# New issue orders for the four engines of a two-layer attention and expert kernel, with the first table load of ScalarE moved ahead of its first copy

### Which function is being tuned?

```python
def attention(q, ctx, tau, delta, Wq, bq, Wk, bk, Wv, bv, Wo, bo):      # 16 heads of 8
    q, k, v = heads(q @ Wq.T + bq), heads(ctx @ Wk.T + bk), heads(ctx @ Wv.T + bv)
    s = einsum('blhe,bshe->bhls', q, k) * tau + delta
    a = softmax(s / sqrt(8))
    return merge(einsum('bhls,bshd->blhd', a, v)) @ Wo.T + bo
def experts_0(x):                     # top 2 of 8, the gates a softmax over the two
    h = relu(einsum('td,edf->etf', x, W1) + b1)       # 8 experts, 128 -> 512
    return weighted_sum(gates, einsum('etf,efd->etd', h, W2) + b2)
def experts_1(x): ...                 # the same with gelu; softmax over 8, top 2, renormalised
x = x + attention_0(layernorm(x), ctx, tau, delta)
x = x + experts_0(layernorm(x))
x = x + attention_1(layernorm(x), ctx, tau, delta)
x = x + experts_1(layernorm(x))
```

### Which lines change?

No operation of the computation changes, only places in lists.

- ScalarE: a one-column exponential on a scratch column (`load_table(ACT.Exp, 2)`), which needs only a constant, becomes the first instruction; before, such a one (`ACT.Exp, 0`) stood fifth. The program has no explicit table loads; they are put in where a function needs another table. The list asks for Gelu with `load_table(ACT.Gelu, 1)` ahead of `router_exponential(1)` of layer 0, where before it stood behind the exponentials of layer 1, batch 0.
- TensorE: `xT1:0,0` stands ahead of `key0:0`, and `value:0` behind the queries. The fills are 15 + 6 + 3 ahead of the first scores (before 18 + 2), and 2 + 5 + 1 + 5 + 2 later (before 3 + 4 + 4 + 1). `O` and `D` pieces of batch 1 in layer 0 stand together, where `H` and `Y` stood between them.
- VectorE and the experts: other places, and 10 `hidden_units` of layer 0 on VectorE, where 13 were.

```diff
 
-fill:18,3,0 fill:2,6,1 key0:0 xT1:0,0 value:0 q:0,0,0 q:0,0,1 key0:1 fA:0 fA:1 fT:0 fBq:0 fT:1 fB:0,0 fB:0,1 fB:1,0 fS:0,0 fS:0,1
-fS:0,2 fS:0,3 fS:1,0 xT1:0,1 fS:1,1 fS:1,2 fS:1,3 key1:0 q:0,1,0 fill:3,5,2 wo:0,0 fill:4,5,3 value:1 A:0,1 xT2:0,0 fill:4,6,4
-H:0,0,0,0 lg:0,0 H:0,0,0,1 fill:1,7,5 H:0,0,1,0 mT:0,1,1 mT:0,1,0 Y:0,0,0,0 Y:0,0,0,1 H:0,0,5,0 H:0,0,5,1 B:0,1,0 H:0,0,2,0
-H:0,0,1,1 Y:0,0,1,0 O:0,1,0 O:0,1,1 D:0,1,0 D:0,1,1 H:0,0,3,0 Y:0,0,1,1 H:0,0,3,1 D:0,1,2 H:0,0,4,0 D:0,1,3 Y:0,0,3,0 O:0,1,2
-H:0,0,2,1 O:0,1,3 Y:0,0,3,1 Y:0,0,2,0 H:0,0,4,1 wo:0,1 Y:0,0,2,1 H:0,0,7,0 Y:0,0,5,0 H:0,0,7,1 Y:0,0,4,0 Y:0,0,5,1 H:0,0,6,0 xT2:0,1
-H:0,0,6,1 Y:0,0,4,1 gT:0,0 H:0,1,0,0 lg:0,1 gb:0,0 Y:0,0,7,0 Y:0,0,7,1 Y:0,0,6,0 Y:0,0,6,1 H:0,1,1,0 Y:0,1,0,0 H:0,1,0,1 Y:0,1,1,0
...
+fill:15,3,0 fill:6,7,1 xT1:0,0 key0:0 q:0,0,0 q:0,0,1 fill:3,4,2 value:0 key0:1 fA:0 fA:1 fBq:0 fT:0 fT:1 fB:0,0 fB:0,1 fB:1,0
+fS:0,0 fS:0,1 fS:0,2 fS:0,3 fS:1,0 fS:1,1 fS:1,2 fS:1,3 xT1:0,1 key1:0 q:0,1,0 fill:2,5,3 wo:0,0 fill:5,5,4 value:1 fill:1,5,5 A:0,1
+xT2:0,0 fill:5,5,6 H:0,0,0,0 H:0,0,0,1 lg:0,0 fill:2,7,7 H:0,0,3,0 mT:0,1,1 mT:0,1,0 Y:0,0,0,0 H:0,0,1,0 B:0,1,0 H:0,0,5,0 Y:0,0,0,1
+H:0,0,5,1 H:0,0,2,0 D:0,1,0 D:0,1,1 O:0,1,0 D:0,1,2 O:0,1,1 D:0,1,3 O:0,1,2 O:0,1,3 H:0,0,1,1 H:0,0,4,0 Y:0,0,1,0 wo:0,1 H:0,0,2,1
+Y:0,0,1,1 H:0,0,6,0 Y:0,0,2,0 H:0,0,4,1 Y:0,0,2,1 gT:0,0 H:0,0,7,0 xT2:0,1 H:0,0,3,1 Y:0,0,4,0 lg:0,1 Y:0,0,4,1 Y:0,0,3,0 Y:0,0,3,1
+H:0,1,0,0 gb:0,0 H:0,0,6,1 Y:0,0,5,0 Y:0,0,5,1 Y:0,0,6,0 H:0,0,7,1 Y:0,0,6,1 Y:0,0,7,0 H:0,1,2,0 Y:0,0,7,1 H:0,1,0,1 H:0,1,1,0
...
@@ block.scalar @@
             act.wait_ge(pool_step, 2)
-            turned(0, 0); keys(0); first_query(0); first_query(2); keys(1); load_table(ACT.Exp, 0); first_maxima_turned()
+            load_table(ACT.Exp, 2); turned(0, 0); keys(0); first_query(0); first_query(2); keys(1); first_maxima_turned()
             first_exponential(0, 0); first_exponential(0, 2); first_exponential(1, 0); first_exponential(1, 2); turned(0, 1)
-            queries(0, 1); late_keys(); stream(0, 0); hidden_units(0, 0, 0, 0); hidden_units(0, 0, 0, 1); router_exponential(0)
-            hidden_units(0, 0, 5, 1); exponential(0, 1, 0); exponential(0, 1, 1); exponential(0, 1, 2); exponential(0, 1, 3)
-            hidden_units(0, 0, 3, 0); hidden_units(0, 0, 3, 1); hidden_units(0, 0, 2, 1); hidden_units(0, 0, 7, 0); stream(0, 1)
-            turned_gates(0, 0); hidden_units(0, 0, 6, 1); router_exponential(1); hidden_units(0, 1, 1, 0)
-            hidden_units(0, 1, 0, 1); hidden_units(0, 1, 5, 0); hidden_units(0, 1, 2, 0); hidden_units(0, 1, 3, 0)
-            hidden_units(0, 1, 4, 0); turned_gates(0, 1); hidden_units(0, 1, 4, 1); hidden_units(0, 1, 7, 0)
-            hidden_units(0, 1, 3, 1); exponential(1, 0, 0); exponential(1, 0, 1); exponential(1, 0, 2); exponential(1, 0, 3)
-            hidden_units(0, 1, 7, 1); load_table(ACT.Gelu, 1); hidden_units(0, 1, 6, 1); stream(1, 0); hidden_units(1, 0, 0, 0)
...
+            queries(0, 1); late_keys(); stream(0, 0); hidden_units(0, 0, 0, 0); hidden_units(0, 0, 3, 0)
+            hidden_units(0, 0, 0, 1); exponential(0, 1, 0); exponential(0, 1, 1); exponential(0, 1, 2); exponential(0, 1, 3)
+            router_exponential(0); hidden_units(0, 0, 1, 1); hidden_units(0, 0, 4, 0); hidden_units(0, 0, 2, 1)
+            hidden_units(0, 0, 6, 0); hidden_units(0, 0, 4, 1); turned_gates(0, 0); stream(0, 1); hidden_units(0, 0, 3, 1)
+            load_table(ACT.Gelu, 1); router_exponential(1); hidden_units(0, 0, 6, 1); hidden_units(0, 0, 7, 1)
+            hidden_units(0, 1, 2, 0); hidden_units(0, 1, 0, 1); hidden_units(0, 1, 1, 0); hidden_units(0, 1, 1, 1)
+            hidden_units(0, 1, 4, 0); hidden_units(0, 1, 4, 1); hidden_units(0, 1, 5, 1); hidden_units(0, 1, 2, 1)
+            hidden_units(0, 1, 3, 0); turned_gates(0, 1); exponential(1, 0, 0); exponential(1, 0, 1); exponential(1, 0, 2)
+            exponential(1, 0, 3); load_table(ACT.Gelu, 3); hidden_units(0, 1, 6, 0); hidden_units(0, 1, 6, 1); stream(1, 0)
...
@@ block.vector @@
-            statistics(0, 0, 0); query_scales(1); query_scales(0); aggregate(0, 0, 0); guard_variance(0, 0, 0); query_biases(0)
-            query_biases(1); normalise(0, 0, 0); first_query(1); first_query(3); statistics(0, 0, 1); add_attention_bias(0, 0)
-            values(0); first_maxima(0); first_maxima(1); aggregate(0, 0, 1); first_queries_with_maxima()
-            guard_variance(0, 0, 1); normalise(0, 0, 1); first_denominators(0); first_denominators(1); softmax_end(0, 0)
-            add_attention_bias(0, 1); add_to_stream("wo", 0, 0); statistics(0, 1, 0); aggregate(0, 1, 0)
-            guard_variance(0, 1, 0); values(1); normalise(0, 1, 0); all_maxima(0, 1); router(0, 0, 0); router(1, 0, 0)
...
+            statistics(0, 0, 0); query_scales(0); aggregate(0, 0, 0); query_scales(1); guard_variance(0, 0, 0); query_biases(0)
+            normalise(0, 0, 0); query_biases(1); statistics(0, 0, 1); aggregate(0, 0, 1); first_query(1)
+            guard_variance(0, 0, 1); first_query(3); add_attention_bias(0, 0); values(0); first_maxima(0); first_maxima(1)
+            first_queries_with_maxima(); normalise(0, 0, 1); first_denominators(0); first_denominators(1); softmax_end(0, 0)
+            add_to_stream("wo", 0, 0); statistics(0, 1, 0); aggregate(0, 1, 0); guard_variance(0, 1, 0); normalise(0, 1, 0)
+            values(1); all_maxima(0, 1); router(0, 0, 0); router(1, 0, 0); add_attention_bias(0, 1); router(2, 0, 0)
...
```

More of the change, by code:

```diff
@@ L80 @@
-H:0,0,2,1 O:0,1,3 Y:0,0,3,1 Y:0,0,2,0 H:0,0,4,1 wo:0,1 Y:0,0,2,1 H:0,0,7,0 Y:0,0,5,0 H:0,0,7,1 Y:0,0,4,0 Y:0,0,5,1 H:0,0,6,0 xT2:0,1
-H:0,0,6,1 Y:0,0,4,1 gT:0,0 H:0,1,0,0 lg:0,1 gb:0,0 Y:0,0,7,0 Y:0,0,7,1 Y:0,0,6,0 Y:0,0,6,1 H:0,1,1,0 Y:0,1,0,0 H:0,1,0,1 Y:0,1,1,0
-H:0,1,5,0 H:0,1,1,1 xT1:1,0 Y:0,1,0,1 H:0,1,2,0 q:1,0,0 H:0,1,5,1 Y:0,1,1,1 H:0,1,3,0 A:1,0 H:0,1,4,0 H:0,1,4,1 gT:0,1 Y:0,1,2,0
-H:0,1,7,0 Y:0,1,3,0 H:0,1,3,1 mT:1,0,1 mT:1,0,0 H:0,1,6,0 H:0,1,2,1 B:1,0,0 Y:0,1,2,1 Y:0,1,3,1 H:0,1,7,1 O:1,0,0 D:1,0,0 O:1,0,1
@@ new lines @@
+H:0,1,0,0 gb:0,0 H:0,0,6,1 Y:0,0,5,0 Y:0,0,5,1 Y:0,0,6,0 H:0,0,7,1 Y:0,0,6,1 Y:0,0,7,0 H:0,1,2,0 Y:0,0,7,1 H:0,1,0,1 H:0,1,1,0
+Y:0,1,0,0 H:0,1,1,1 H:0,1,4,0 xT1:1,0 Y:0,1,0,1 H:0,1,4,1 q:1,0,0 H:0,1,5,0 Y:0,1,1,0 H:0,1,5,1 Y:0,1,1,1 A:1,0 H:0,1,2,1 gT:0,1
+H:0,1,3,0 Y:0,1,2,0 H:0,1,3,1 Y:0,1,2,1 H:0,1,7,0 mT:1,0,0 mT:1,0,1 Y:0,1,3,0 H:0,1,7,1 B:1,0,0 Y:0,1,4,0 Y:0,1,3,1 Y:0,1,4,1
+O:1,0,0 D:1,0,0 D:1,0,1 O:1,0,1 D:1,0,2 D:1,0,3 O:1,0,2 O:1,0,3 H:0,1,6,0 Y:0,1,5,0 gb:0,1 wo:1,0 Y:0,1,5,1 H:0,1,6,1 Y:0,1,6,0
@@ new lines @@
+Y:0,1,7,0 Y:0,1,7,1 Y:0,1,6,1 xT2:1,0 H:1,0,0,0 lg:1,0 H:1,0,0,1 H:1,0,1,0 xT1:1,1 H:1,0,1,1 q:1,1,0 H:1,0,2,0 Y:1,0,1,0 H:1,0,2,1
+A:1,1 H:1,0,3,0 H:1,0,3,1 Y:1,0,0,0 Y:1,0,1,1 H:1,0,4,0 H:1,0,4,1 mT:1,1,1 mT:1,1,0 Y:1,0,0,1 H:1,0,5,0 B:1,1,0 H:1,0,5,1 Y:1,0,3,0
+Y:1,0,2,0 O:1,1,0 D:1,1,0 D:1,1,1 D:1,1,2 D:1,1,3 O:1,1,1 O:1,1,2 O:1,1,3 Y:1,0,3,1 Y:1,0,2,1 wo:1,1 H:1,0,6,0 Y:1,0,5,0 Y:1,0,5,1
+H:1,0,6,1 Y:1,0,4,0 Y:1,0,4,1 gT:1,0 xT2:1,1 H:1,0,7,0 H:1,0,7,1 lg:1,1 H:1,1,0,0 H:1,1,0,1 gb:1,0 Y:1,0,7,0 H:1,1,1,0 Y:1,1,0,0
@@ L92 @@
+H:1,1,1,1 Y:1,1,0,1 H:1,1,2,0 Y:1,1,1,0 Y:1,1,1,1 H:1,1,2,1 H:1,1,3,0 Y:1,0,6,0 Y:1,1,2,0 H:1,1,3,1 Y:1,0,6,1 gT:1,1 H:1,1,4,0
+Y:1,1,2,1 H:1,1,4,1 Y:1,1,3,0 Y:1,1,3,1 Y:1,0,7,1 H:1,1,5,0 H:1,1,5,1 Y:1,1,4,0 Y:1,1,4,1 H:1,1,6,0 H:1,1,6,1 Y:1,1,5,0 Y:1,1,5,1
+gb:1,1 H:1,1,7,0 H:1,1,7,1 Y:1,1,6,0 Y:1,1,6,1 Y:1,1,7,0 Y:1,1,7,1
 """
@@ L667, in _ @@
-            hidden_units(0, 1, 3, 1); exponential(1, 0, 0); exponential(1, 0, 1); exponential(1, 0, 2); exponential(1, 0, 3)
-            hidden_units(0, 1, 7, 1); load_table(ACT.Gelu, 1); hidden_units(0, 1, 6, 1); stream(1, 0); hidden_units(1, 0, 0, 0)
-            hidden_units(1, 0, 0, 1); hidden_units(1, 0, 1, 0); turned(1, 1); load_table(ACT.Gelu, 3); hidden_units(1, 0, 1, 1)
-            hidden_units(1, 0, 2, 0); hidden_units(1, 0, 2, 1); hidden_units(1, 0, 3, 0); hidden_units(1, 0, 4, 0)
@@ L671, in _ @@
[L671 to L675, removed]
@@ L676, in _ @@
-            hidden_units(1, 1, 4, 0); hidden_units(1, 1, 4, 1); hidden_units(1, 1, 5, 0); hidden_units(1, 1, 5, 1)
-            hidden_units(1, 1, 6, 0); hidden_units(1, 1, 6, 1); hidden_units(1, 1, 7, 0); hidden_units(1, 1, 7, 1)
+            queries(0, 1); late_keys(); stream(0, 0); hidden_units(0, 0, 0, 0); hidden_units(0, 0, 3, 0)
+            hidden_units(0, 0, 0, 1); exponential(0, 1, 0); exponential(0, 1, 1); exponential(0, 1, 2); exponential(0, 1, 3)
+            router_exponential(0); hidden_units(0, 0, 1, 1); hidden_units(0, 0, 4, 0); hidden_units(0, 0, 2, 1)
@@ new lines, in _ @@
+            exponential(1, 0, 3); load_table(ACT.Gelu, 3); hidden_units(0, 1, 6, 0); hidden_units(0, 1, 6, 1); stream(1, 0)
+            hidden_units(1, 0, 0, 0); hidden_units(1, 0, 0, 1); hidden_units(1, 0, 1, 0); hidden_units(1, 0, 1, 1)
```

(55 more changed lines are left out.)

### Where does the old version spend its time?

How to read it: one execution, slowest core, us unless ns; L and a number is a source line. 1 busy time by engine, 2 the same in 40 slices (tenths; PEclk the granted TensorE clock), 3 DMA queues, 4 the chain that set the end, 5 groups by cost and what they waited for, 6 DMA issues and landing times.

```text
span 104.8 us, 2888 instructions; the slowest of 8 cores (103.7 to 104.8 us)
## 1 busy us (share of the span) xinstructions
PE 98.7 (94%) x1098; PEld 88.6 (84%) x1098; DVE 62.6 (60%) x209; ACT 52.0 (50%) x150; POOL 10.7 (10%) x21
## 2 busy tenths in 40 slices
PE   5996799999999999999899999999999999999991
PEld 4785567779887799999798999988988999999990
DVE  5803954789763677777966376659843844642331
ACT  0028245535364221354382933684789446777540
POOL 7500020020000001020000002530000022300000
PEclk9999999999999999999999999999999999999999
DMA  2999999999997100000000000000000000000000
GB/s 42 182 276 293 320 330 355 303 314 358 334 319 250 39 0 0 6 3 0 0 6 0 0 6 0 3 0 0 0 6 0 0 6 0 0 25 9 0 0 25
DMA packets 3503, 9.99 MB, mean 95 GB/s; under 512 B 401, under 2 KB 1057, under 8 KB 3490
## 3 DMA queue, kind: packets, MB, share of 16 engines
q1 hardware_dynamic: 3328, 9.60, 29.5%
q10 hardware_dynamic: 162, 0.21, 0.6%
HBM read 9.68 MB, written 0.13 MB: 94 GB/s over the span
## 4 chain that ended last, share of the span: by engine, by line
PE 92%; issue 3%; DVE 2%; ACT 1%; ACTq 0%
PE banks L540 30%; PE banks L547 29%; PE banks L364 5%; PE banks L470 3%; PE banks L485 3%; PE banks L508 3%; PE banks L497 3%; PE banks L453 2%; PE banks L406 1%; PE banks L477 1%; PE banks L373 1%; DVE max_cols L771 1%; PE banks L400 1%; PE banks L375 1%; PE banks L517 1%
## 5 line engine op out<-in xcount | busy, mean ns | idle before, releaser
L642 ACT ACTIVATE hidden<-banks,late_sb 128x128 f32<-128x128 f32 x102 | 31.1, 368 | 25.5 <-PE banks L540 25.3
L540 PE MATMUL banks<-xt,w_sb 128*128 128x128 f32 x256 | 38.4, 282 | 0.1
L547 PE MATMUL banks<-w_sb,hidden 128*128 128x128 f32 x256 | 35.8, 278 | 0.0
L540 PEld LDWEIGHTS banks<-xt,w_sb 128*128 128x128 f32 x256 | 32.8, 191 | 1.9 <-issue 0.8
L547 PEld LDWEIGHTS banks<-w_sb,hidden 128*128 128x128 f32 x256 | 31.8, 192 | 1.1 <-issue 0.8
L330 POOL TENSOR_TENSOR rstd<-var_eps,minus_half 128x1 f32<-128x1 f32 x8 | 4.4, 556 | 75.0 <-DVE var_eps L714 75.0
L913 DVE SCALAR_TENSOR_TENSOR ctx_sb<-banks,gates_wide,ctx_sb 128x128 f32<-128x128 f32 x16 | 5.6, 351 | 6.6 <-PE banks L547 5.9
L897 DVE TENSOR_SCALAR hidden<-banks,late_sb 128x128 f32<-128x128 f32 x26 | 7.8, 344 | 2.3 <-PE banks L540 2.2
L913 DVE SCALAR_TENSOR_TENSOR early_sb<-banks,gates_wide,early_sb 128x128 f32<-128x128 f32 x16 | 5.6, 347 | 4.3 <-PE banks L547 3.7
L610 ACT ACTIVATE probs<-banks 128x512 f32<-128x512 f32 x12 | 6.2, 605 | 2.8 <-PE banks L485 2.8
L364 PE MATMUL banks<-warm 128*128 128x256 bf16 x32 | 6.4, 365 | 1.1 <-DVE warm L928 1.1
(11 more groups left out here) (114 smaller groups left out, 110.9 us busy)
## 6 DMA issues: line engine op xcount, KB each, us to landing
w_sb<-experts SPq DMA_DIRECT2D x16, 512.0 KB, 14.2
attn_w_sb<-attn_w SPq DMA_DIRECT2D x1, 384.0 KB, 6.5
late_sb<-late SPq DMA_DIRECT2D x1, 272.0 KB, 5.5
ctx_sb<-ctx_w SPq DMA_DIRECT2D x1, 256.0 KB, 5.3
ctx_sb<-ctx_w ACTq DMA_DIRECT2D x1, 192.0 KB, 2.9
early_sb<-early SPq DMA_DIRECT2D x1, 72.0 KB, 2.5
second_sb<-second SPq DMA_DIRECT2D x1, 64.0 KB, 2.9
out<-early_sb SPq DMA_DIRECT2D x1, 64.0 KB, 1.6
```

Of the source, the lines that this page charges most:

```text
L540: last = pe.matmul(bank_of(piece)[:, columns(n)], w_sb[:, layer, e, columns(2 * half + n)], xt2[:, b, :], start=True, stop=True)
L547: last = pe.matmul(y_of(layer, b, e), hidden_of(layer, b, e)[:, c, :], w_sb[:, layer, e, FF + c * P:FF + (c + 1) * P], start=c == 0, stop= ...
L642: ins = act.activation(hidden_of(layer, b, e)[:, c, :], bank_of(piece)[:, columns(n)], (ACT.Relu, ACT.Gelu)[layer], bias=late_sb[:, C_B1 + ...
```

### How long did it take before?

| | us |
|---|---|
| time, median of 3 runs | 106.75 (106.48 to 106.76) |
| profiled execution, its own time | 106.61 |
| its span on the slowest core (cores: 103.7 to 104.8) | 104.8 |
| TensorE busy | 98.7 (94%) |
| VectorE busy | 62.6 (60%) |
| ScalarE busy | 52.0 (50%) |
| GpSimd busy | 10.7 (10%) |
| table loads of ScalarE | 4, each 1.28: 1 at line 588, 2 at line 656, 1 at line 642 |

### What was predicted before the run?

The prediction took most of the kernel to be bound by TensorE, busy for 94% of the span. From 106.75 us it took 0.8 for the head and zero for the new orders, giving 105.95 us, range 105.1 to 106.9.

### What happened to the run time?

The kernel now needs 2.4% less time.

The kernel after takes 104.10 us (median of 4, 103.85 to 104.23), against 106.73 for the kernel before on the same chip; the ratio is 0.9756, 95% interval 0.9729 to 0.9782. In some executions of these kernels the cores of one die show a lower granted clock and the time is over 1.5% longer; times and ratios leave these out.

The account below looks back on a forecast made before the run.

Parts of the forecast that it names:

- the new orders: Middle of the kernel, TensorE idle 0.31 us from 50 to 60 us: some tenths won or lost there, counted as zero.
- The head: Start of the kernel: first table load, 1.28 us, moves into ScalarE's idle time; first scores at 9.7 against 10.50, 0.8 gained.
- One term of the sum for the head: Query matmuls before the first scores: 0.71 us in 7.3 + 0.71 + 0.33 + 0.44 + 0.89 = 9.7.
- the two loads thrown away: Layer 0, second router exponential: two more 1.28 us loads, expected mostly hidden; if TensorE starves, 107.2 to 107.9; slower 0.11.

### Why the prediction came out too small

**The main cause of the outcome is the changes of array shape on TensorE.** The kernel got 2.6 us faster, 106.73 to 104.10. Of the 2.16 us by which the mean span shrank, 1.45 lie between the first expert matmul and the last matmul, where TensorE has hardly any idle time in either trace. What shrank is the number of times that TensorE goes from whole-array matmuls (experts, transposes) to matmuls on quarters of the array (weighted values, denominators) and back: from 8 visits to 3 in that stretch. A visit cost 0.33 us: a lone piece of eight quarter matmuls took 0.36 us where one in company took 0.22, and the whole-array piece between two such lone ones 0.64 where one among its like took 0.45. Moving only the quarter pieces together in the kernel before, with two transposes that stood among them, gave 105.01 us against 106.88 (ratio 0.9796, 0.9733 to 0.9859); with 12 visits more in the kernel after, at the same work, it took 110.73 us against 107.87, 2.86 more.

The Trainium skill, page "TensorEngine Tiling (Array Packing)", section "Key Properties", says that "changing tiling mode (not just tile) drains the TensorE". The traces here agree in that every such change delays the next start, and give it a price: 0.24 us a visit among matmuls on zeros and 0.33 among f32 expert matmuls.

**The step that failed: "the new orders can win or lose some tenths there. I count zero."** The prediction looked in the middle only for idle time, found 0.31 us between 50 and 60 us, and put the term for the new orders at nothing. It measured 1.45 us. Its premise, a busy TensorE has nothing to give, is wrong in this profile: a matmul's record lasts about 280 ns while the next starts after 112, so a delay of 0.1 between two starts is covered by the record before it and counts as busy. The rows to look at were those of starts, where a lone denominators piece took 0.36 us and one in company 0.22, and a hidden-units piece between two lone ones 0.64 instead of 0.45. The diff showed all eight pieces of batch 1 in layer 0 brought into one place; that needed a price, and the timeline of before had it: four visits less at 0.33 are 1.3 us. A smaller gain of the same sort, two transposes taken out from between the quarter pieces, was missed as well.

**The head: right in mechanism.** The prediction said that the first table load, 1.28 us between the transpose and the first copy, would vanish into idle time and bring the first scores forward by 0.8. They came forward by 0.58 in the mean of the cores, with the first input landing 0.18 later in that run, and the first expert matmul by 0.69, which includes a part for a transpose taken out of the first batch's sums. The scratch exponential moved first in the kernel before, alone, took it from 106.88 to 106.04 (ratio 0.9917, 0.9883 to 0.9951). With the load put back late in the kernel after, the cores at the full granted clock had a mean span 0.83 us longer (102.76 against 101.93). One term of the sum for the head was too large: the queries were given 0.71 us, the length of their row, but the matmuls behind them start 0.44 after them (7.44 to 7.88). It was set against one core that started its scores late, 10.50 where the mean of the eight was 9.92.

**Right: the two loads thrown away cost TensorE nothing where they stand.** The new order of ScalarE loads the Gelu table and then the exponential's again, 2.6 us, ahead of the second router exponential, and the prediction's way to a slower kernel was that TensorE would starve of hidden units. The timeline after shows ScalarE in both loads and TensorE on its pieces with no idle time between them. Read from start to start, the 38 matmuls from the first load to 1.5 us behind the second follow at about 112 ns each, but for one at 160, so about 0.05 us was lost at most. No run leaves only these loads out.

```profile
36.60 1.58 PE L547 MATMUL banks<-w_sb,hidden 128*128 128x128 f32 x12
36.85 1.28 ACT L656 ACT_TABLE_LOAD   x1
38.02 0.61 PE L540 MATMUL banks<-xt,w_sb 128*128 128x128 f32 x4
...
38.35 1.28 ACT L653 ACT_TABLE_LOAD   x1
...
39.13 1.50 PE L547 MATMUL banks<-w_sb,hidden 128*128 128x128 f32 x12
```

**The other new places brought nothing visible.** With only the quarter pieces gathered and the load first, and every other piece of the kernel before in its old place, the time is 104.06 us (ratio 0.9708, 0.9630 to 0.9787) against 104.10 (0.9756, 0.9729 to 0.9782). Behind the first expert matmul waits moved about but did not shrink: TensorE's idle time there is 0.76 us before and 0.91 after, in the mean of the cores.

### What carries over to other kernels?

On an engine that the page calls busy, read the times from start to start of like pieces in different company before saying that nothing is to be won; records that overlap hide delays shorter than themselves. Keep matmuls on parts of the array together, and keep transposes and pads on the whole array out from between them: here each visit cost about a quarter to a third of a microsecond, and gathering them brought most of the gain, more than the new places of everything else. A scratch activation ahead of the first real one moved the first table load into the wait for inputs, worth about 0.9 us here (ratio 0.9917).

### What was not expected of the hardware?

- A change between whole-array and quarter-array matmuls cost 93 ns on the way in (205 against 112) and 114 on the way out (203 against the 89 after which another quarter piece follows). The second f32 matmul behind the way out was late by another 101 ns; with bf16 zeros in its place the interval was 119 ns, where zeros among themselves take 109. Why the f32 pair pays more was not tried.
- The table load of 1.28 us, begun 0.3 us into 1.1 us of key matmuls, still moved the queries by 0.81 us (6.88 on one core of the kernel after, 7.69 with the load late), as the copy that waits behind it needs another 0.28.
